# One decoder layer stack on one core: the FFN's jobs of a row moved one tile earlier in every engine's order

## The chip, the cores and the metric

The kernel runs on one core of a Trainium2 chip. The time is that of the device, in microseconds, from one launch. Lower is better.

## The reference

The input x is 4 sequences of 512 tokens with 128 features. Cut to what matters:

```python
x = x + attn(layernorm(x))                # one head, causal
x = x + xattn(ctx, ctx, layernorm(x))     # 16 heads of 8, feature map exp(z), exp(-z)
y = layernorm(x)
for i in range(6):                        # L0_ffn
    y = attn_layer(shift_tokens(y), Wqkv[i], q_scale[i], k_scale[i], Wo[i]) + y
    y = ffn_layer(shift_tokens(y), ln_g[i], ln_b[i], W1[i], b1[i], W2[i], b2[i]) + y
return x + y
```

`attn_layer` has 16 heads of 64: q and k are normalised over a head, rotated by tables, and attend in windows of 32 tokens that see the window before. `ffn_layer` normalises, projects 128 features up to 2 x 341, multiplies one half with gelu of the other, and projects back to 128. `shift_tokens` moves half of the features by one token.

## The kernel before

Two parts follow each other in one program. `front` computes the two attentions of the first lines. `stack` runs the six layers. Its unit is a tile of 128 tokens; four tiles are a row (one sequence in one layer). There are 24 rows and 96 tiles, numbered through all layers, so that tile 16 begins layer 1.

Each engine has its own program, a loop `rounds(body)` that calls `body(it, j, t)` with t = 4 it + j. A body lists jobs by hand: each is a call for a tile at some distance (`project(t, 0)`, `attend(t - 4)`) or for a row (`ffn_gate(it - 2, 1)`) that only issues when j has a given value. A job waits on semaphores for its data and for the reader of the buffer that it will write; the list is the only order on an engine. "The tile" of a body below is its t.

The jobs of one tile of attention, by engine:

- TensorE: `transpose_x`, six projections `project(t, 0..5)` of 512 columns, three matmuls each, into banks 0 and 1 in turn, `transpose_q`, `transpose_k`, `scores`, `transpose_prob`, `attend`, `out_proj`. The transposes share banks 2 and 3, `attend` uses 6 and 3.
- ScalarE: copies out of PSUM (`shift_x`, `store_q`, `store_k`, `store_values`, `store_prob`, `store_att`, `copy_x`), squares, and exponentials of the scores.
- VectorE: `cos_part` and `sin_part` (the tables times the projections), `square_sum`, `root_step` 0 to 7 (the reciprocal roots, a chain of eight small instructions that wait for one another), the mask, maximum, difference, `prob_sum` and `prob_inv`, and `add_attention` at the end of the body. Root steps 4 and 5 (lines 1611 and 1613) read `root_c` twice from SBUF.
- GpSimd: `normalise` (times the root, line 1475), `rotate` (line 1467), `normalise_prob` in two halves (line 1483), `low_x` (line 1459).

The jobs of a row's FFN: `shift_row` on SP copies the row into `f_x` with four DMAs; `ffn_statistics` on VectorE, and the four variances join the root chain of one tile (36 columns instead of 32); `normalise_ffn` on GpSimd; `ffn_transpose`, `ffn_normT`, `low_ffn`; three gates and three values (`ffn_gate`, `ffn_value`, three matmuls each), gelu and bias on ScalarE (line 1407 and 1415), three products on GpSimd (line 1509), `ffn_out` (24 matmuls) and `add_ffn`. `ffn_transpose`, `ffn_out`, `out_proj`, `transpose_x` and the up-projections share bank 7; `bank_turn` makes each wait for the reader of the one before. So `ffn_out` waits for `add_attention` of the same body.

SP's queue is a list too: for tile t it loads the next layer's weights when their last reader is done (`load_next` in parts 0, 1 and 2 for wq, wk and wv at the last tile of a layer, `load_ffn` and `load_w2` at the tenth), then `shift_row`, then `shift_values(t)`, which waits for the scores of the tile before:

```python
                last = at == BATCH * GPB - 1 and layer + 1 < DEPTH
                if last:
                    load_next(layer, 0)
                    load_next(layer, 1)
                if (t - -1) % GPB == 0 and (t - -1) // GPB >= 2:
                    shift_row((t - -1) // GPB - 2)
```

## Time and profile before

| | |
|---|---|
| median of 3 runs | 1751.12 us (1750.76 to 1751.89) |
| the profiled execution, its time | 1758.74 us |
| its span, first to last instruction | 1756.9 us |
| mean granted TensorE clock | 0.972 |
| busy: TensorE, VectorE | 1622.8 us (92%), 1540.4 us (88%) |
| busy: GpSimd, ScalarE | 1367.8 us (78%), 1292.5 us (74%) |
| chain that ended last, by engine | PE 53%, DVE 22%, issue 11%, ACT 6%, DMA 4%, SPq 3% |

Times in the rows are microseconds from the span's start unless marked ns. PE is TensorE, DVE VectorE, ACT ScalarE, POOL GpSimd, SP the sync engine. Busy is the time in which an engine works on an instruction; the end of a matmul is modelled, so a busy TensorE is not one at its peak.

### The profile page before, as it was taken

What the parts mean: (1) busy time and instruction counts of PE and PEld (TensorE: products, weight loads), DVE (VectorE), ACT (ScalarE), POOL (GpSimd) and SP (SyncE); (2) the same over time, 40 slices, a digit from 0 to 9 for tenths busy, and PEclk for the clock granted to TensorE, in tenths of its full rate; (3) what the DMA queues carried; (4) which work ended last, traced back from release to release, by engine and by line L of the source; (5) the groups of instructions that cost most, each with busy time, mean ns of one, the idle gap of its engine ahead of it and who ended that gap; (6) DMA issues with size and microseconds to landing.
All of it is one profiled execution on the core that took longest, in us unless ns stands there. A gap on an engine that the chain in (4) does not pass through costs nothing.

```text
span 1756.9 us, 65116 instructions
## 1 busy us (share of the span) xinstructions
PE 1622.8 (92%) x26583; PEld 1329.5 (76%) x26583; DVE 1540.4 (88%) x3027; ACT 1292.5 (74%) x2473; POOL 1367.8 (78%) x972
## 2 busy tenths in 40 slices
PE   6678869999999999999999999999999999999996
PEld 4445548878788888888887888887888887888875
DVE  5578879999899999899999899998999998999971
ACT  3456657787787788678777877877877787787773
POOL 4445668788888888888888888887888888888863
PEclk8779999999999999999999999999999999999998
DMA  3734311111311213221113112103122122112111
GB/s 106 263 128 174 115 44 47 44 41 36 113 45 40 56 45 89 60 53 42 46 41 116 42 47 59 44 26 113 44 54 55 41 81 59 41 45 61 32 36 55
DMA packets 81083, 117.70 MB, mean 67 GB/s; under 512 B 41691, under 2 KB 55188, under 8 KB 80660
## 3 DMA queue, kind: packets, MB, share of 16 engines
q1 hardware_dynamic: 80210, 113.27, 21.9%
q8 instruction: 214, 3.51, 0.8%
q14 instruction: 81, 0.66, 0.1%
q10 hardware_dynamic: 578, 0.26, 0.1%
HBM read 38.72 MB, written 21.32 MB: 34 GB/s over the span
## 4 chain that ended last, share of the span: by engine, by line
PE 53%; DVE 22%; issue 11%; ACT 6%; DMA 4%; SPq 3%; POOL 1%; ACTq 0%; DVEq 0%; POOLq 0%
PE banks L1221 6%; PE banks L1208 6%; PE banks L1124 5%; PE banks L1170 5%; PE banks L1266 4%; PE banks L1126 4%; PE banks L1125 4%; DMA low<-w_low 4%; PE banks L1183 3%; DVE ssq L1576 3%; DVE qk_c L1558 3%; PE banks L1148 3%; PE banks L1138 3%; DVE qk_s L1569 2%; DVE banks L1625 2%
## 5 line engine op out<-in xcount | busy, mean ns | idle before, releaser
L1467 POOL TENSOR_TENSOR qk_c<-qk_c,qk_s 128x1024 f32<-128x1024 f32 x192 | 459.8, 2395 | 144.2 <-DVE qk_s L1569 142.5
L1475 POOL TENSOR_TENSOR qk_c<-qk_c,nrm 128x1024 f32<-128x1024 f32 x192 | 362.5, 1904 | 39.0 <-DVE nrm L1617 39.0
L1124 PE MATMUL banks<-high,xT 128*128 128x512 f32 x576 | 277.6, 482 | 32.9 <-DMA low<-w_low 17.0
L1379 ACT COPY pbd<-banks 64x512 f32<-64x512 f32 x192 | 112.0, 583 | 261.2 <-PE banks L1183 261.2
L1558 DVE TENSOR_TENSOR qk_c<-banks,rot 128x512 f32<-128x512 f32 x384 | 261.8, 682 | 29.7 <-ACT sq L1335 29.3
L1569 DVE TENSOR_TENSOR qk_s<-banks,rot 128x512 f32<-128x512 f32 x384 | 261.3, 681 | 0.0
L1335 ACT ACTIVATE sq<-banks 128x512 f32<-128x512 f32 x384 | 231.2, 632 | 3.9 <-PE banks L1126 3.4
L1576 DVE TENSOR_REDUCE ssq<-sq 128x16 f32<-128x1024 f32 x192 | 232.1, 1209 | 0.0
L1126 PE MATMUL banks<-high,xT 128*128 128x512 f32 x576 | 229.5, 399 | 0.0
L1125 PE MATMUL banks<-low,xT 128*128 128x512 f32 x576 | 227.5, 395 | 0.0
L1483 POOL TENSOR_TENSOR prob<-prob,pinv 128x512 f32<-128x512 f32 x192 | 200.2, 1044 | 34.6 <-DVE pinv L1653 31.5
L1208 PE MATMUL banks<-pbd,v_back 128*64 128x64 f32 x3072 | 189.3, 225 | 6.8 <-issue 2.0
L1208 PEld LDWEIGHTS banks<-pbd,v_back 128*64 128x64 f32 x3072 | 163.2, 138 | 40.0 <-issue 40.0
L1221 PEld LDWEIGHTS banks<-wo,attT 128*128 128x128 f32 x1536 | 185.2, 191 | 10.1 <-issue 1.1
L1221 PE MATMUL banks<-wo,attT 128*128 128x128 f32 x1536 | 187.1, 275 | 0.8 <-ACT f_v L1415 0.4
L1208 PE MATMUL banks<-pbd,v_own 128*64 128x64 f32 x3072 | 185.6, 222 | 0.0
L1208 PEld LDWEIGHTS banks<-pbd,v_own 128*64 128x64 f32 x3072 | 163.7, 138 | 0.0
L1124 PEld LDWEIGHTS banks<-high,xT 128*128 128x128 f32 x576 | 110.1, 191 | 70.0 <-DVE qk_s L1569 21.8
L1645 DVE TENSOR_REDUCE psm<-prob 128x16 f32<-128x1024 f32 x96 | 116.6, 1214 | 38.8 <-ACT prob L1369 38.8
L1170 PE MATMUL banks<-kT,qT 64*32 64x64 f32 x12288 | 143.3, 225 | 4.0 <-issue 4.0
L1345 ACT COPY v_own<-banks 128x512 f32<-128x512 f32 x192 | 116.3, 606 | 40.9 <-PE banks L1126 40.8
L1170 PEld LDWEIGHTS banks<-kT,qT 64*32 64x32 f32 x12288 | 127.2, 105 | 19.7 <-issue 19.7
(158 smaller groups left out, 3797.6 us busy)
## 6 DMA issues: line engine op xcount, KB each, us to landing
v_back<-v_own SPq DMA_DIRECT2D x96, 384.0 KB, 3.7
front_raw<-in_L_ffn_Wqkv_dram SPq DMA_DIRECT2D x18, 512.0 KB, 5.5
v_back<-v_own SPq DMA_DIRECT2D x72, 128.0 KB, 2.4
w_high<-high SPq DMA_DIRECT2D x15, 512.0 KB, 2.7
w_low<-low SPq DMA_DIRECT2D x15, 512.0 KB, 4.1
high<-w_high SPq DMA_DIRECT2D x15, 512.0 KB, 5.3
low<-w_low SPq DMA_DIRECT2D x15, 512.0 KB, 6.9
wo<-in_L_ffn_Wo_dram SPq DMA_DIRECT2D x6, 512.0 KB, 5.3
```

The source lines that it names most:

```text
L1124: pe.matmul(bank[n % 2][:, :], xT[:, 1, lo:lo + P], w_hi[:, col:col + 512], start=True, stop=False)
L1125: pe.matmul(bank[n % 2][:, :], xT[:, 0, lo:lo + P], w_lo[:, col:col + 512], start=False, stop=False)
L1126: pe.matmul(bank[n % 2][:, :], xT[:, 0, lo:lo + P], w_hi[:, col:col + 512], start=False, stop=True).then_inc(s[("proj0", "proj1")[n % 2]], 1)
L1170: last = pe.matmul(bank[4 + hp][o:o + WIN, P * c + 64 * half_w:P * c + 64 * half_w + 64], qT[r, pair, WIN * w:WIN * w + WIN], kT[r, pair, ...
L1208: last = pe.matmul(dst[64 * hp:64 * hp + 64, :, wpar, :], v, pbd[:, 4 * hp + pair // 2, :, q0:q0 + WIN], start=True, stop=True)
L1221: last = pe.matmul(bank[7][:, 0:D], attT[:, c, :], wo[:, t // (BATCH * GPB) % 2, c, :], start=(c == 0), stop=(c == PAIRS - 1))
L1335: act.activation(sq[:, n % 2, :], bank[n % 2][:, :], ACT.Square).then_inc(s["sqr"], 1)
L1467: pool.tensor_tensor(x, x, qk_s[:, kind, :], ALU.add).then_inc(s["rotd"], 1)
L1475: pool.tensor_tensor(x, x, bcast(nrm[:, t % 2, HEADS * kind:HEADS * (kind + 1)], 2, DH), ALU.mult).then_inc(s[("qn", "kn")[kind]], 1)
L1558: dve.tensor_tensor(qk_c[:, t % 2, kind, 512 * half:512 * half + 512].rearrange("p (h d) -> p h d", d=DH), bank[n % 2][:, :].rearrange("p ...
L1569: dve.tensor_tensor(dst[:, :, ::-1, :], b, bcast(table(t, 2 * kind + 1).rearrange("p (r d) -> p r d", r=2), 1, 8), ALU.mult).then_inc(s["a ...
L1576: dve.tensor_reduce(ssq[:, t % 2, HEADS * kind:HEADS * (kind + 1)], sq[:, :, :].rearrange("p n (h d) -> p (n h) d", d=DH), AX.X, ALU.add). ...
```

## The change

All jobs of a row's FFN are called one tile earlier on every engine, and so are the loads of the FFN's weights on SP (at tile 8 of a layer instead of 9). In the body of a row's tiles with j = 0, 1, 2, 3:

| | before | after |
|---|---|---|
| TensorE | value 1, value 2; out, transpose; value 0, gate 0; gate 1, gate 2 | out, transpose; value 0, gate 0; gate 1, gate 2; value 1, value 2 |
| VectorE | -; statistics; add_ffn; - | statistics; add_ffn; -; - |
| GpSimd | products 1, 2; norm, low; -; product 0 | norm, low; -; product 0; products 1, 2 |

Value 0 stands before `project(t, 0)` instead of behind it. The root chain that carries the variances is now that of the last tile before (`norm_tile`), which runs in the body with j = 0. For the very last row `normalise_ffn`, `low_ffn` and the products are done by VectorE (`last_norm`, `last_low`, `last_product`) instead of GpSimd.

Beside it the order inside the bodies changes. TensorE: the first half of `transpose_k` moves ahead of `attend`, `transpose_x` ahead of `project(t, 2)`. ScalarE: `store_att` ahead of `store_values`, `squares` ahead of `store_k` and of `store_q`, `copy_x` between the halves of `store_prob`. VectorE: `square_sum(t - 1, 1)` (and the statistics) ahead of `prob_sum`, root step 0 ahead of `prob_inv`, root step 7 ahead of `cos_part(t, 0)`. GpSimd: `low_x` ahead of the second rotation. SP: `load_next(layer, 2)` ahead of `shift_values`. In the front `normalise_row(b + 1, 0)` stands ahead of a block of statistics.

```diff
@@ front, VectorE
+            if b < BATCH - 1:
+                normalise_row(b + 1, 0)
             if b == 2:
                 dve.wait_ge(s_att, 2 * GPB)
                 dve.wait_ge(s_pa, GPB * b + GPB)
                 statistics(stream, 0, 2 * GPB, bank[6])
-            if b < BATCH - 1:
-                normalise_row(b + 1, 0)
@@ which tile's roots carry the variances
+    def norm_tile(r):
+        return GPB * (r + 2) - 1
+
     def norm_row(t):
 
-        r = t // GPB - 2
-        return r if t % GPB == 0 and row_on(r) else None
+        r = (t + 1) // GPB - 2
+        return r if (t + 1) % GPB == 0 and row_on(r) else None
@@ SP
-                if layer > 0 and at == 9:
+                if layer > 0 and at == 8:
...
-                shift_values(t)
                 if last:
                     load_next(layer, 2)
+                shift_values(t)
@@ TensorE
             attend(t - 4)
             project(t - 1, 4)
-            transpose_k(t - 2, 0)
             project(t - 1, 5)
-            if j == 0:
-                ffn_value(it - 3, 1)
             if j == 3:
+                ffn_value(it - 2, 1)
+            if j == 1:
+                ffn_value(it - 2, 0)
+            if j == 2:
                 ffn_gate(it - 2, 1)
             project(t, 0)
-            if j == 2:
-                ffn_value(it - 2, 0)
             transpose_k(t - 2, 1)
             project(t, 1)
             out_proj(t - 4)
             transpose_prob(t - 3, 0)
             scores(t - 2)
-            if j == 1:
+            if j == 0:
                 ffn_out(it - 3)
             transpose_prob(t - 3, 1)
+            transpose_x(t + 2)
             project(t, 2)
-            transpose_x(t + 2)
             transpose_q(t - 1, 0)
             transpose_q(t - 1, 1)
             project(t, 3)
+            if j == 3:
+                ffn_value(it - 2, 2)
             if j == 0:
-                ffn_value(it - 3, 2)
+                ffn_transpose(it - 2)
             if j == 2:
+                ffn_gate(it - 2, 2)
+            if j == 1:
                 ffn_gate(it - 2, 0)
-            if j == 1:
-                ffn_transpose(it - 2)
-            if j == 3:
-                ffn_gate(it - 2, 2)
+            transpose_k(t - 1, 0)
@@ ScalarE
-            exponentials(t - 3, 1)
-            if j == 3:
+            if j == 2:
                 store_gate(it - 2, 0)
+            store_att(t - 4, 0)
             store_values(t - 1, 0)
-            store_att(t - 4, 0)
             store_att(t - 4, 1)
             store_values(t - 1, 1)
...
+            squares(t, 0)
             store_k(t - 2, 0)
...
             store_prob(t - 3, 0)
+            copy_x(t + 3)
             store_prob(t - 3, 1)
             shift_x(t + 2)
+            squares(t, 2)
             store_q(t - 1, 0)
             store_q(t - 1, 1)
...
             exponentials(t - 2, 0)
+            exponentials(t - 2, 1)
@@ GpSimd
             normalise(t - 1, 0)
-            if j == 1:
+            if j == 0:
                 normalise_ffn(it - 2)
             normalise(t - 1, 1)
+            if j == 3:
+                ffn_product(it - 2, 1)
             rotate(t, 0)
             if j == 0:
-                ffn_product(it - 3, 1)
-            if j == 1:
                 low_ffn(it - 2)
+            if j == 2:
+                ffn_product(it - 2, 0)
+            low_x(t + 3)
+            rotate(t, 1)
             if j == 3:
-                ffn_product(it - 2, 0)
-            rotate(t, 1)
+                ffn_product(it - 2, 2)
             normalise_prob(t - 2, 0)
-            low_x(t + 3)
             normalise_prob(t - 2, 1)
-            if j == 0:
-                ffn_product(it - 3, 2)
@@ VectorE, the last row's own jobs, and the order
+        def last_norm(r):
+            if r != NIT - 1:
+                return
+            t = norm_tile(r)
+            dve.wait_ge(s["nr"], roots_to(t))
+            for j in range(GPB):
+                last = dve.tensor_scalar(f_n[:, j, :], f_x[:, j, :], mv[:, j, 0:1],
+                                         nrm[:, t % 2, NROOT + j:NROOT + j + 1], ALU.subtract, ALU.mult)
+            last.then_inc(s["f3"], 1)
...
-            if j == 2:
+            if j == 1:
                 add_ffn(it - 3)
...
+            square_sum(t - 1, 1)
+            if j == 0:
+                ffn_statistics(it - 2)
             prob_sum(t - 3)
-            square_sum(t - 1, 1)
+            root_step(t - 1, 0)
             prob_inv(t - 3)
-            if j == 1:
-                ffn_statistics(it - 2)
-            root_step(t - 1, 0)
             root_step(t - 1, 1)
...
             root_step(t - 1, 6)
+            root_step(t - 1, 7)
             cos_part(t, 0)
-            root_step(t - 1, 7)
             sin_part(t, 0)
             add_attention(t - 4)
             cos_part(t, 1)
+            if j == 0:
+                last_norm(it - 2)
+            if j == 1:
+                last_low(it - 2)
+            if j == 2:
+                last_product(it - 2, 0)
+            if j == 3:
+                last_product(it - 2, 1)
+                last_product(it - 2, 2)
```

## Rows read from the trace of the kernel before

**Rows 1.** Busy us of PE, PEld, DVE, ACT, POOL by stretch; last: 20 rows.

```profile
443.22:505.70 62.48, 59.28 (x1076) 50.15 (x1066) 56.96 (x107) 48.81 (x95) 52.24 (x37) 1.00 0.30 89
...
938.59:1001.38 62.79, 59.24 (x1074) 50.12 (x1066) 57.18 (x107) 48.80 (x95) 52.12 (x37) 1.00 0.30 88
1062.39:1123.53 61.14, 59.54 (x1075) 50.13 (x1066) 57.09 (x107) 48.81 (x95) 52.22 (x37) 1.00 0.20 53
...
1432.63:1496.34 63.71, 60.59 (x1044) 51.23 (x1034) 56.80 (x107) 48.60 (x94) 52.18 (x37) 0.97 0.29 87
443.22:1679.87 1236.65, 1194.63 (x21100) 1006.98 (x21090) 1144.03 (x2121) 976.35 (x1877) 1043.36 (x719) 1.00 0.21 57
```

**Rows 2.** VectorE in order of time, an ordinary row: start, us, what [idle before].

```profile
1062.39 1.21 DVE L1576 TENSOR_REDUCE ssq<-sq 128x16 f32<-128x1024 f32 x1
...
1071.26 1.22 DVE L1645 TENSOR_REDUCE psm<-prob 128x16 f32<-128x1024 f32 x1 [1.15 <-ACT prob L1369]
...
1077.17 1.21 DVE L1576 TENSOR_REDUCE ssq<-sq 128x16 f32<-128x1024 f32 x1
...
1087.22 0.81 DVE L1668 BATCH_NORM_STATS2 st<-f_x 128x6 f32<-128x128 f32 x4
...
1088.90 0.17 DVE L1593 TENSOR_SCALAR banks<-mv 128x4 f32<-128x4 f32 x1 [0.46 <-DVE mv L1671]
...
1089.89 1.25 DVE L1611 SCALAR_TENSOR_TENSOR banks<-root_c 128x36 f32<-128x36 f32 x1
...
1093.38 1.21 DVE L1576 TENSOR_REDUCE ssq<-sq 128x16 f32<-128x1024 f32 x1
...
1103.00 1.22 DVE L1645 TENSOR_REDUCE psm<-prob 128x16 f32<-128x1024 f32 x1 [0.58 <-ACT prob L1369]
...
1108.98 1.21 DVE L1576 TENSOR_REDUCE ssq<-sq 128x16 f32<-128x1024 f32 x1
...
1123.53 1.21 DVE L1576 TENSOR_REDUCE ssq<-sq 128x16 f32<-128x1024 f32 x1
```

**Rows 3.** Groups by line and shape: busy us, mean ns of one, idle before.

```profile
L1407 ACT ACT_TABLE_LOAD x23 | 29.5, 1283 | 0.4
...
L1613 DVE SCALAR_TENSOR_TENSOR banks<-root_c 128x36 f32<-128x36 f32 x22 | 22.2, 1010 | 0.0
...
L1613 DVE SCALAR_TENSOR_TENSOR banks<-root_c 128x32 f32<-128x32 f32 x74 | 21.2, 287 | 0.0
```

**Rows 4.** GpSimd in order of time, the same row.

```profile
1089.81 1.28 POOL L1509 TENSOR_TENSOR f_h<-f_h,f_v 85x512 f32<-85x512 f32 x1
...
1094.04 3.13 POOL L1492 TENSOR_SCALAR f_n<-f_x,mv,nrm 128x128 f32<-128x128 f32 x4
```

**Rows 5.** TensorE in order of time: a layer's start, the ordinary row.

```profile
963.15 0.50 PE L1124 MATMUL banks<-high,xT 128*128 128x512 f32 x1 [2.58 <-DMA low<-w_low]
...
1092.92 2.94 PE L1266 MATMUL banks<-w,f_h 128*128 128x128 f32 x24 [1.41 <-DVE stream L1660]
```

**Rows 6.** VectorE in the last two tiles, which have no low_x.

```profile
1662.53 1.09 DVE L1613 SCALAR_TENSOR_TENSOR banks<-root_c 128x32 f32<-128x32 f32 x1
...
1676.94 0.19 DVE L1613 SCALAR_TENSOR_TENSOR banks<-root_c 128x32 f32<-128x32 f32 x1
```

**Rows 7.** SP's last f_x; DMA in 40 slices of 938:955, then of 1062:1079.

```profile
947.71 0.89 SPq L1052 DMA_DIRECT2D f_x<-stream  x1
...
DMA  0000105705989879997989999999995320000001
...
DMA  0000109229699993100000000000000000000100
```

**Rows 8.** The front: all engines from 53.8 us.

```profile
53.87 1.12 DVE L778 TENSOR_SCALAR front_xn<-stream,front_mv,front_lw 128x128 f32<-128x128 f32 x4
...
55.04 0.48 PE L419 MATMUL banks<-ident,front_xn 128*128 128x128 f32 x1 [5.78 <-DVE front_xn L778]
```

**Rows 9.** VectorE in the tail.

```profile
1736.36 2.49 DVE L1692 TENSOR_TENSOR v_own<-v_own,stream 128x512 f32<-128x512 f32 x4
```

More of the change, by code:

```diff
@@ L966, in roots_to @@
     def roots_to(t):
-        return max(0, min(t, TILES - 1) + 1) + sum(1 for r in range(NIT - 2, NIT) if GPB * (r + 2) <= t)
+        return max(0, min(t, TILES - 1) + 1) + (1 if t >= norm_tile(NIT - 1) else 0)
     def slot(t):
@@ L1418, in body @@
         def body(it, j, t):
-            exponentials(t - 3, 1)
-            if j == 3:
+            if j == 2:
                 store_gate(it - 2, 0)
+            store_att(t - 4, 0)
             store_values(t - 1, 0)
-            store_att(t - 4, 0)
             store_att(t - 4, 1)
             store_values(t - 1, 1)
-            if j == 0:
-                store_value(it - 3, 1)
             if j == 3:
+                store_value(it - 2, 1)
+            if j == 1:
+                store_value(it - 2, 0)
+            if j == 2:
                 store_gate(it - 2, 1)
+            squares(t, 0)
             store_k(t - 2, 0)
-            if j == 2:
-                store_value(it - 2, 0)
-            squares(t, 0)
             store_k(t - 2, 1)
@@ L1436, in body @@
             store_prob(t - 3, 0)
+            copy_x(t + 3)
             store_prob(t - 3, 1)
             shift_x(t + 2)
+            squares(t, 2)
             store_q(t - 1, 0)
             store_q(t - 1, 1)
-            squares(t, 2)
             squares(t, 3)
+            if j == 2:
+                store_gate(it - 2, 2)
+            if j == 3:
+                store_value(it - 2, 2)
             if j == 0:
-                store_value(it - 3, 2)
-            if j == 1:
                 ffn_normT(it - 2)
-            copy_x(t + 3)
-            if j == 3:
-                store_gate(it - 2, 2)
             exponentials(t - 2, 0)
+            exponentials(t - 2, 1)
         rounds(body)
@@ L1485, in normalise_ffn @@
         def normalise_ffn(r):
-            if not row_on(r):
+            if not 0 <= r < NIT - 1:
                 return
-            t = GPB * (r + 2)
+            t = norm_tile(r)
             pool.wait_ge(s["nr"], roots_to(t))
@@ L1496, in low_ffn @@
         def low_ffn(r):
-            if not row_on(r):
+            if not 0 <= r < NIT - 1:
                 return
@@ L1503, in ffn_product @@
         def ffn_product(r, c):
-            if not row_on(r):
+            if not 0 <= r < NIT - 1:
                 return
@@ L1524, in body @@
             normalise(t - 1, 0)
[L1525 removed]
+            if j == 0:
                 normalise_ffn(it - 2)
             normalise(t - 1, 1)
+            if j == 3:
+                ffn_product(it - 2, 1)
             rotate(t, 0)
             if j == 0:
[L1530 to L1531 removed]
                 low_ffn(it - 2)
+            if j == 2:
+                ffn_product(it - 2, 0)
+            low_x(t + 3)
+            rotate(t, 1)
             if j == 3:
[L1534 to L1535 removed]
+                ffn_product(it - 2, 2)
             normalise_prob(t - 2, 0)
[L1537 removed]
             normalise_prob(t - 2, 1)
[L1539 to L1540 removed]
         pool.memset(xT[:, :, 0:1].bitcast(F32), 0.0).then_inc(s["zeroed"], 1)
@@ L1682, in add_ffn, with last_low, last_product @@
             dve.tensor_tensor(x, b, x, ALU.add).then_inc(s["fadd"], 1)
+        def last_norm(r):
+            if r != NIT - 1:
+                return
+            t = norm_tile(r)
+            dve.wait_ge(s["nr"], roots_to(t))
[3 more added lines that the diff above has]
+            last.then_inc(s["f3"], 1)
+        def last_low(r):
+            if r != NIT - 1:
+                return
+            dve.wait_ge(s["f4"], r + 1)
+            dve.tensor_tensor(f_nT_lo[:, :], f_n[:, :, :].rearrange("p j d -> p (j d)"), f_nT[:, :].bitcast(F32),
+                              ALU.subtract).then_inc(s["f5"], 1)
+        def last_product(r, c):
+            if r != NIT - 1:
+                return
+            m = FCH[c][1]
+            dve.wait_ge(s["fg"], 3 * r + c + 1)
+            dve.wait_ge(s["fv"], 3 * r + c + 1)
+            dve.tensor_tensor(f_h[0:m, c, :], f_h[0:m, c, :], f_v[0:m, c % 2, :], ALU.mult).then_inc(s["fh"], 1)
         def sum_rows():
@@ L1697, in body @@
             score_mask(t - 3)
-            if j == 2:
+            if j == 1:
                 add_ffn(it - 3)
@@ L1723, in body @@
             cos_part(t, 1)
+            if j == 0:
+                last_norm(it - 2)
+            if j == 1:
+                last_low(it - 2)
+            if j == 2:
+                last_product(it - 2, 0)
+            if j == 3:
+                last_product(it - 2, 1)
+                last_product(it - 2, 2)
         rounds(body)
```

2 lines of the change are left out of this document (removed).

## The prediction

> **What bounds the kernel now.** I read the busy time in stretches of one row first, then the order of instructions on VectorE, GpSimd and TensorE inside one row, and last the DMA queue and the two ends. A row is four tiles. From the start of the second layer to the last attention tile the 20 rows take 1236.65 us, of which TensorE is busy 97% and VectorE 93% [rows 1]. Five of them begin a layer; they take 62.48 (the first) to 63.71 us (the last), 318.35 together. The other 15 share 918.3 us, 61.2 us each. So a layer's start costs about 2.4 us over an ordinary row, 12 us in all. In an ordinary row of 61.14 us TensorE is busy 59.54 and VectorE 57.09: both are near their limit, and nothing else is near (GpSimd 52.22, ScalarE 48.81) [rows 1]. What can be won lies in the few waits of these two.
>
> VectorE's row shows them [rows 2]. The four tiles take 14.78, 16.21, 15.60 and 14.55 us (from one ssq start that opens a tile to the next). The first has a wait of 1.15 us for ScalarE's exponential, the third one of 0.58; the second has 0.46 behind the moments, and a root step that takes 1.25 us instead of 0.2. The rest of the waits are shorter, for ScalarE's squares. Without waits a bare tile is 14.78 - 1.15 = 13.6 us. The 1.25 us is no arithmetic: the step that works on root_c alone takes 287 ns with 32 columns and 1010 ns with 36, in the one tile of four that carries the FFN's variances [rows 3]. In that tile GpSimd runs a product f_h of 1.28 us over it (1089.81 to 1091.09) [rows 4]. TensorE waits 1.41 us in the same place, because ffn_out shares bank 7 with the attention sum, which stands at the end of VectorE's tile [rows 5].
>
> **The change, part by part.** The FFN jobs keep their work and move as a group, so TensorE, ScalarE and GpSimd issue the same instructions in a row; what changes is which wait each meets.
>
> VectorE. The second square sum goes ahead of the probability sum. It costs nothing (its squares are long there) and fills the waits of 1.15 and 0.58 us [rows 2]. The statistics go between square sum and probability sum: their work, 1088.90 - 1087.22 - 0.46 = 1.2 us, stays, the 0.46 us behind them goes. The seventh root step now stands right behind the sixth and has to wait for its end, some 0.23 us between starts instead of 0.1, so about 0.1 us more a tile; the first root step between probability sum and reciprocal gives the same back. ScalarE's squares before the key copy remove most of the short ones.
>
> The contention moves as well. GpSimd's low_x no longer lies between the two halves of normalise_prob. The root steps on root_c run right behind the reciprocal, as those halves do. Today low_x follows the first half, and the step mostly slips through (the mean of 287 ns with 32 columns [rows 3]). The last two tiles have no low_x and show the two halves back to back: once the step takes 1.09 us (1662.53), once 0.19 (1676.94) [rows 6]. So the price is 0 or 0.9 us a tile. In the tile with 36 columns I take 0.9 us, since the mean of 1010 ns says that such a step normally loses; in the other three I take a quarter to a half of the time, as the mean of 287 against 190 ns and the two cases say: 0.3 us each. Upper bound: 0.9 in all. The Trainium skill (SBUF — State Buffer, section "SBUF: two separate sides") says that whichever of the two starts first holds the shared ports for its whole instruction; by that the step would always lose, since the second half starts first, and the sum would be that of the second rival. The case of 1676.94 contradicts it here, that of 1662.53 agrees.
>
> VectorE's new row: 4 x 13.6 + a later start of the step behind the first half, 4 x 0.2 + statistics and variances 1.3 + add_ffn 0.6 + contention 0.9 + 3 x 0.3 = 58.9 us.
>
> TensorE. Its row of work is 59.5 us. The wait before ffn_out stays, since statistics, widened root steps and ffn_out move together; it shrinks from 1.41 to about 0.8, because the second square sum's filled wait and the lost 0.46 bring the attention sum forward. The table load for gelu (1.28 us, once a row, and as much for the return to exp [rows 3]) delays store_values as before; TensorE meets it in two tiles, but its up-projection in front of project(t, 0) covers half. Row: 59.5 + 0.8 + 0.1 = 60.4 us. That exceeds VectorE's 58.9, so TensorE sets it. K's first transpose now stands before attend, some 2.8 us earlier; it needs GpSimd's second normalise, which follows the FFN's four pieces of 3.13 us from 1094.04 [rows 4] and one of its own of 1.9, so today about 1099.1, when TensorE begins attend (6.6 us after ffn_out's 1092.92 [rows 5]). Now the roots end 0.6 us earlier against the attention sum that frees ffn_out, since two products of the next tile stand between them. That is the cover, and it is thin; if it is gone, attend is what is late next. The value projection before project(t, 0) needs low_ffn and has about 1 us of cover by the same count.
>
> GpSimd's products move into its own waits (it is idle 8.9 us of the row [rows 1]): the first two lie before a rotation that waits for VectorE anyway, the last under the statistics.
>
> Ordinary rows: 61.2 - 60.4 = 0.8. Tiles 8 to 95 have FFN work beside them, 22 rows: -17.6 us.
>
> **The loads at a layer's start.** Here a gain becomes a wait. shift_row issues f_x on SP behind the loads of the next wq and wk. In an ordinary row DMA traffic ends in the 17th of 40 slices of 1062 to 1079, about 1069.2, 6.8 us into the tile. At a layer's start the last f_x is issued at 947.71, and traffic ends only in the 33rd slice of 938 to 955, about 952.0 [rows 7]. The statistics used to come 25 us into that pair of tiles. Now they come behind the second square sum. That is 7.65 + 1.13 = 8.8 us into the tile (the psm of the first tile starts 8.87 us in, 1.15 + 0.07 of it wait [rows 2], and the square sum takes its place), 947.4 in a tile that starts at 938.59. VectorE, with roots, sines and the next tile behind it, waits some 5 us, the landing's message included. TensorE is soon out of work as well, since transpose_prob needs the reciprocal behind the same wait. Five layer starts: +25 us. Against it the load of wv no longer stands behind shift_values, and TensorE's 2.58 us for it (963.15 [rows 5]) go, with all of the 12 us of today's excess. Net +13 us. The FFN weights are asked for a tile earlier, as they are used; no change.
>
> The first eight tiles have no FFN: only contention and order, +1 us.
>
> **The two ends.** In the front, the normalisation of row 3 stood behind statistics that wait 1.75 us and run 4.6 us; TensorE waits 5.78 us for it [rows 8]. It now fills that wait. TensorE then meets the next dependency, the attention sum behind the statistics: -2.7 us. At the end the last row's normalise, low part and products go from GpSimd to VectorE: 3.13 us [rows 4] against 1.12 (four such in the front [rows 8]), 1.28 against 0.62 (a quarter of 2.49 [rows 9]), and once more for the last product. With bank 7 free earlier (ffn_out of the row before is issued a tile sooner) that is 2.2 + 0.6 + 0.6, and 0.6 for one tile less of tail: -4 us.
>
> **Sum.** -17.6 + 13 + 1 - 2.7 - 4 = about -10 us. The rows are of one execution of 1758.74 us (span 1756.9, 1.84 around it), which becomes 1748; it stood 7.6 above the median of the runs, 1751.12, so the same difference gives 1741 us.
>
> **Rivals.** First, the change does not reach its aim in ordinary rows: the waits reappear elsewhere, since two engines at 97% and 93% feed each other, and the row stays 61.2. Then 13 + 1 - 6.7 = +7, 1758 us. For it speaks that VectorE's spare time is only 1.5 us a row; against it that the filled waits (1.15, 0.46, 0.58) are plain. Second, on the other side and by one mechanism: the root step loses to the second half of normalise_prob in every tile. It decides from three of four tiles on: VectorE's row becomes 58.9 + 3 x 0.6 = 60.7, with the half microsecond that it waits in turn 61.2 or more, and the first eight tiles lose 0.9 each: +7 + 13 - 6.7 = +14, 1765 us. Third, the tiles pack better than I think (contention stays rare and the wait before ffn_out vanishes): a row of 59.4, -40 + 13 + 1 - 6.7 = -32, 1719 us. Against it stands TensorE's own 59.5.
>
> **Chances.** Forecast (1732 to 1749) 0.43, first rival 0.17, second 0.21, third 0.14, else 0.05. A measurement of this kernel can tell about 0.2%, 3.5 us, from no change. Faster by more 0.56, within it 0.14, slower by more 0.30. Unknown costs run from 1719 to 1765; eight times in ten 1723 to 1765.
>
> **What the next profile would show.** Right: statistics with a DMA wait of about 5 us five times and none elsewhere; psm waits near zero; ordinary rows of 60.4; ffn_out still waiting for the attention sum; no wait on low<-w_low at wv; 36-column step about 1 us, 32-column step 0.3 to 0.5 in the mean. Wrong: a 32-column mean near 1.1 us (second rival); TensorE waiting on GpSimd's qk_c before K's transpose, or on f_nT_lo (first rival); f_x landing before the statistics at a layer's start (13 too much in my sum).

## The result, and the profile after

The changed kernel takes 1768.88 us (median of 4 runs, 1767.56 to 1769.96) beside 1750.94 of the kernel before on the same chip: a ratio of 1.0095, with a 95% interval of 1.0078 to 1.0113. It is 17.9 us slower, where the forecast was 1741 and the range ended at 1765. Its profiled execution took 1767.56 us, a span of 1765.7. Its lines in the stack stand three below those of the listing before (L1576 is now L1579, L1613 is L1616, L1660 is L1663).

Busy time in the same stretches as in [rows 1]: the first row of the second layer, that of the fourth, an ordinary row, and the 20 rows together.

```profile
442.39:510.09 67.70, 61.05 (x1068) 51.70 (x1065) 59.38 (x107) 49.40 (x95) 51.72 (x36) 0.95 0.27 82
942.85:1009.90 67.05, 61.63 (x1124) 52.09 (x1118) 60.17 (x108) 49.99 (x96) 51.79 (x36) 0.97 0.27 83
1319.29:1379.76 60.47, 59.20 (x1024) 49.99 (x1010) 58.51 (x107) 48.90 (x94) 52.27 (x38) 1.00 0.21 54
442.39:1688.70 1246.31, 1194.31 (x21093) 1012.66 (x21090) 1181.07 (x2122) 986.66 (x1877) 1039.37 (x718) 0.99 0.20 56
```

The 20 rows take 9.7 us more than before. The five that begin a layer take 67.7, 66.6, 67.1, 66.8 and 67.4 us, 335.6 together, against 318.4: 17.2 us lost. The other 15 share 910.7, 60.72 each against 61.22: 7.5 us won. TensorE's busy time is that of before (1194.3 and 1194.6), VectorE's has grown by 37 us (1181.1 against 1144.0), although it has the same work. The granted TensorE clock is 0.95 to 0.97 in all five rows that begin a layer and 1.00 in the others: in each of the five it stands at the lower of its two levels for 3.4 us, once for 6.8.

The waits, as line, releaser, total us, times, longest.

```profile
DVE st L1671 <- DMA f_x<-stream: 34.6, 6, 6.7
DVE stream L1663 <- PE banks L1224: 29.3, 32, 8.2
PE banks L1186 <- POOL prob L1486: 23.0, 7, 5.5
...
PE banks L1127 <- DMA low<-w_low: 6.7, 5, 1.8
```

The waits of [rows 2] are gone (psm 38.8 to 3.5 us in all, the cosine products for ScalarE's squares 29.3 to 1.6), and TensorE's wait for loads fell from 17.0 us in ten to 6.7 in five. In their place VectorE waits for f_x, and TensorE for the probabilities behind it. A layer's start, on VectorE and on SP, in order of time:

```profile
942.85 1.21 DVE L1579 TENSOR_REDUCE ssq<-sq 128x16 f32<-128x1024 f32 x1
...
950.48 1.21 DVE L1579 TENSOR_REDUCE ssq<-sq 128x16 f32<-128x1024 f32 x1
957.68 0.87 DVE L1671 BATCH_NORM_STATS2 st<-f_x 128x6 f32<-128x128 f32 x4 [5.99 <-DMA f_x<-stream]
...
964.80 1.21 DVE L1579 TENSOR_REDUCE ssq<-sq 128x16 f32<-128x1024 f32 x1
```

```profile
945.93 0.54 SPq L1004 DMA_DIRECT2D high<-w_high  x1
...
947.92 0.77 SPq L1004 DMA_DIRECT2D low<-w_low  x1
948.79 0.69 SPq L1052 DMA_DIRECT2D f_x<-stream  x1
...
952.40 0.89 SPq L1055 DMA_DIRECT2D f_x<-stream  x1
```

f_x is issued behind 2 MB of weights and is there at 957.7, 14.8 us into a tile that asks for it at 8.8. That tile takes 21.95 us instead of the 15.88 of an ordinary row.

Now the ordinary row's first tile, VectorE and then GpSimd:

```profile
1319.29 1.21 DVE L1579 TENSOR_REDUCE ssq<-sq 128x16 f32<-128x1024 f32 x1
...
1328.05 0.86 DVE L1671 BATCH_NORM_STATS2 st<-f_x 128x6 f32<-128x128 f32 x4
...
1330.50 0.24 DVE L1656 RECIPROCAL pinv<-psm 128x16 f32<-128x16 f32 x1
...
1331.35 0.59 DVE L1614 SCALAR_TENSOR_TENSOR banks<-root_c 128x36 f32<-128x36 f32 x1
1331.85 1.09 DVE L1616 SCALAR_TENSOR_TENSOR banks<-root_c 128x36 f32<-128x36 f32 x1
1332.85 0.18 DVE L1618 SCALAR_TENSOR_TENSOR nrm<-banks,nrm 128x36 f32<-128x36 f32 x1
...
1335.17 1.21 DVE L1579 TENSOR_REDUCE ssq<-sq 128x16 f32<-128x1024 f32 x1
```

```profile
1329.43 1.28 POOL L1512 TENSOR_TENSOR f_h<-f_h,f_v 85x512 f32<-85x512 f32 x1
1330.83 2.04 POOL L1486 TENSOR_TENSOR prob<-prob,pinv 128x512 f32<-128x512 f32 x2
```

VectorE is idle for 0.2 us in all of this tile. The reciprocal releases GpSimd's two halves of normalise_prob at 1330.83; the first ends about 1331.85, the second 1332.87. VectorE's step 4 (L1614) starts inside the first half and ends with it; step 5 (L1616) ends with the second. Steps that need 0.2 us last 0.6 and 1.1. Grouped by shape (busy us, mean ns of one, idle before), against 287 and 1010 ns for step 5 in [rows 3]:

```profile
L1614 DVE SCALAR_TENSOR_TENSOR banks<-root_c 128x32 f32<-128x32 f32 x73 | 53.0, 725 | 2.5
L1616 DVE SCALAR_TENSOR_TENSOR banks<-root_c 128x32 f32<-128x32 f32 x73 | 46.0, 630 | 0.0
L1616 DVE SCALAR_TENSOR_TENSOR banks<-root_c 128x36 f32<-128x36 f32 x23 | 25.0, 1087 | 0.0
L1614 DVE SCALAR_TENSOR_TENSOR banks<-root_c 128x36 f32<-128x36 f32 x23 | 13.5, 587 | 0.8
```

From the start of step 4 to the end of step 5 the four tiles of a row take 1.59, 1.90, 1.15 and 0.90 us, 5.5 together, against 0.49, 1.43, 0.58 and 0.51, 3.0, before (means of 22 rows). In the first tile both steps are held in all 22 rows. So they are in the second in 21 of 22, where GpSimd is later: its rotation (L1470) holds step 4, the first half step 5. In the third and fourth the first half starts 0.46 us ahead of step 4 in every row; step 5 becomes ready as that half ends, and it slips in ahead of the second in 12 and 18 rows (0.74 us for both steps), is held in the other 10 and 4 (1.64 us).

Which engine sets a tile is read from the idle time of each. The four tiles of this row, with the busy time of PE, PEld, DVE, ACT and POOL:

```profile
1319.29:1335.17 15.88, 15.09 (x310) 12.29 (x294) 15.67 (x35) 11.82 (x24) 13.46 (x10) 1.00 0.22 54
1335.17:1350.93 15.76, 15.41 (x219) 13.71 (x220) 15.41 (x27) 11.45 (x22) 14.74 (x13) 1.00 0.34 91
1350.93:1365.28 14.35, 14.26 (x267) 11.89 (x253) 13.72 (x26) 12.76 (x25) 11.66 (x9) 1.00 0.10 30
1365.28:1379.76 14.48, 14.44 (x273) 12.10 (x270) 13.71 (x25) 12.87 (x25) 12.41 (x9) 1.00 0.14 39
```

In the mean of the 15 ordinary rows TensorE is idle for 0.76, 0.45, 0.09 and 0.07 us in the four tiles, VectorE for 0.22, 0.54, 0.41 and 0.55. So VectorE sets the first tile, TensorE the third and the fourth; in the second neither stands out.

### The profile page after: what moved, and what is told of

Its sections match the earlier page's. It is cut to its first block, busy times and chain, and to the rows that moved or that the text cites. A ratio compares the mean times of both kernels' runs of the same rounds, so it can differ in the third digit from the quotient of the medians.

```text
span 1765.7 us, 65107 instructions
## 1 busy us (share of the span) xinstructions
PE 1619.1 (92%) x26583; PEld 1332.0 (75%) x26583; DVE 1589.4 (90%) x3028; ACT 1304.5 (74%) x2473; POOL 1355.7 (77%) x964
## 4 chain that ended last, share of the span: by engine, by line
PE 54%; DVE 28%; issue 10%; POOL 4%; SPq 2%; ACT 2%; DMA 1%; DVEq 0%; ACTq 0%; POOLq 0%
PE banks L1211 7%; PE banks L1224 6%; PE banks L1127 6%; PE banks L1129 4%; PE banks L1128 4%; DVE qk_c L1561 4%; DVE ssq L1579 4%; PE banks L1269 4%; PE banks L1173 4%; DVE qk_s L1572 4%; PE banks L1141 3%; PE banks L1151 3%; PE banks L1186 3%; DVE banks L1628 2%; DVE smax L1634 2%
## 5 line engine op out<-in xcount | busy, mean ns | idle before, releaser
L1470 POOL TENSOR_TENSOR qk_c<-qk_c,qk_s 128x1024 f32<-128x1024 f32 x192 | 459.7, 2394 | 157.8 <-DVE qk_s L1572 156.9
L1127 PE MATMUL banks<-high,xT 128*128 128x512 f32 x576 | 271.0, 470 | 24.7 <-DVE qk_s L1572 13.0
L1338 ACT ACTIVATE sq<-banks 128x512 f32<-128x512 f32 x384 | 239.1, 623 | 24.4 <-PE banks L1129 14.3
L1579 DVE TENSOR_REDUCE ssq<-sq 128x16 f32<-128x1024 f32 x192 | 232.0, 1208 | 0.0
L1129 PE MATMUL banks<-high,xT 128*128 128x512 f32 x576 | 229.9, 399 | 0.0
L1211 PEld LDWEIGHTS banks<-pbd,v_back 128*64 128x64 f32 x3072 | 156.5, 138 | 19.1 <-issue 19.1
L1127 PEld LDWEIGHTS banks<-high,xT 128*128 128x128 f32 x576 | 109.6, 190 | 75.3 <-issue 28.2
L1211 PEld LDWEIGHTS banks<-pbd,v_own 128*64 128x64 f32 x3072 | 156.9, 138 | 0.0
L1186 PE MATMUL banks<-ident,prob 128*128 128x128 f32 x768 | 121.5, 282 | 23.5 <-POOL prob L1486 23.0
L1129 PEld LDWEIGHTS banks<-high,xT 128*128 128x128 f32 x576 | 109.5, 190 | 25.7
```

The costliest lines, as they stand in the source:

```text
L1127: pe.matmul(bank[n % 2][:, :], xT[:, 1, lo:lo + P], w_hi[:, col:col + 512], start=True, stop=False)
L1129: pe.matmul(bank[n % 2][:, :], xT[:, 0, lo:lo + P], w_hi[:, col:col + 512], start=False, stop=True).then_inc(s[("proj0", "proj1")[n % 2]], 1)
L1211: last = pe.matmul(dst[64 * hp:64 * hp + 64, :, wpar, :], v, pbd[:, 4 * hp + pair // 2, :, q0:q0 + WIN], start=True, stop=True)
L1338: act.activation(sq[:, n % 2, :], bank[n % 2][:, :], ACT.Square).then_inc(s["sqr"], 1)
L1470: pool.tensor_tensor(x, x, qk_s[:, kind, :], ALU.add).then_inc(s["rotd"], 1)
L1579: dve.tensor_reduce(ssq[:, t % 2, HEADS * kind:HEADS * (kind + 1)], sq[:, :, :].rearrange("p n (h d) -> p (n h) d", d=DH), AX.X, ALU.add). ...
```

## The experiments

Each was timed in five rounds against the kernel before unless it says otherwise. "Layer start" and "ordinary row" are means over a profile, from the ssq that opens a tile on VectorE to that of four tiles later: 67.1 and 60.7 us in the changed kernel; 63.7 and 61.2 before.

**e1, copies between the loads.**

```diff
                 if last:
                     load_next(layer, 0)
-                    load_next(layer, 1)
                 if (t - -1) % GPB == 0 and (t - -1) // GPB >= 2:
                     shift_row((t - -1) // GPB - 2)
                 if last:
+                    load_next(layer, 1)
                     load_next(layer, 2)
```

> The changed kernel (1768.9 us), with one order altered on SyncE at the end of a layer: the four copies of the residual rows into f_x are issued after the load of the query weights and before those of the key and value weights, instead of behind the first two loads. In the trace of the changed kernel the statistics of the first tile of a layer wait 6.0 us for f_x, which lands behind 2 MB of weights, and that tile takes 22.2 us where the same tile of other rows takes 15.9. Theory of the late rows: with 1 MB ahead of them the rows land about 4 us sooner, the tile falls to about 18, and five layer starts give back 17 to 20 us: 1750. The key weights, landing later, are wanted only in the next tile. Theory of the shared port (the blocked root steps are what made the kernel slower): nothing of it is touched here, 1769 within 3.

Measured: 1750.59 us, ratio 0.9994 (0.9978 to 1.001). The 18 us of the whole loss are back. The layer start is 63.5 us, the wait for f_x 18.8 us in six (34.6 before this edit). At the same layer's start:

```profile
948.85 0.87 DVE L1671 BATCH_NORM_STATS2 st<-f_x 128x6 f32<-128x128 f32 x4 [3.95 <-DMA f_x<-stream]
```

The expected gain held. The wait shrank but did not go.

**e2, copies ahead of all loads.**

```diff
-                if last:
-                    load_next(layer, 0)
-                    load_next(layer, 1)
                 if (t - -1) % GPB == 0 and (t - -1) // GPB >= 2:
                     shift_row((t - -1) // GPB - 2)
                 if last:
+                    load_next(layer, 0)
+                    load_next(layer, 1)
                     load_next(layer, 2)
```

> As the run before, but the four copies into f_x go ahead of all three loads of weights. Theory of the late rows: VectorE's wait for f_x goes altogether, but the query weights are issued 4.5 us later, and TensorE, which waits 1.8 us for them now, would wait about 6 at its first projection of the layer; so the gain is smaller than with the copies in the middle, 5 to 15 us in all: 1754 to 1764. Theory of the shared port: 1769 within 3.

Measured: 1752.84 us, 1.0002 (0.9982 to 1.0021), just below the expected 1754 to 1764; a layer start takes 64.0 us. No wait for f_x is left among the costlier ones; TensorE's for the query weights has grown instead:

```profile
PE banks L1126 <- DMA low<-w_low: 16.7, 5, 3.8
```

One queue carries what two engines want at nearly the same moment; whoever goes second waits. The order q, f_x, k, v was the better of the two, by less than the measurement tells.

**e9, and issued sooner.** As e1, and the shifted values of the layer's last-but-one tile go behind the loads.

```diff
-                shift_values(t)
+                if last:
+                    shift_values(t - 1)
+                if not (at == BATCH * GPB - 2 and layer + 1 < DEPTH):
+                    shift_values(t)
```

> The changed kernel with the copies into f_x behind the query weights alone, as in the run with the copies between the loads, and in addition the shifted values of the last-but-one tile of a layer issued behind all three loads instead of ahead of the first. The query weights are then issued as soon as the last tile's projection has read the old ones, and the copies follow about 3.5 us sooner than there. There VectorE still waited 18.8 us in six waits for f_x and TensorE 7 to 8 for the query weights, and a layer start took 63.5 us against 60.8 of an ordinary row. Theory of the late rows: both waits go, layer starts fall to about 61, another 10 to 14 us: 1736 to 1741. Rival: the wait is one for DMA bandwidth and moves on to the key weights, the next to land: 1748 to 1753.

Measured: 1732.74 us, 0.9881 (0.9863 to 0.99), 36 us under the changed kernel and below the expected 1736 to 1741. shift_values(t - 1) had been waiting for the last scores with the query weights behind it. The first copy is now issued 5 us sooner in the tile, and the statistics do not wait for it:

```profile
927.85 0.69 SPq L1052 DMA_DIRECT2D f_x<-stream  x1
...
935.72 0.86 DVE L1674 BATCH_NORM_STATS2 st<-f_x 128x6 f32<-128x128 f32 x4
```

```profile
926.96:987.43 60.47, 59.22 (x1060) 50.17 (x1046) 58.53 (x108) 49.26 (x95) 52.33 (x38) 1.00 0.28 84
```

That is a layer's start, and it takes what an ordinary row takes (60.5 us in the mean of the five). So the late loads cost the changed kernel 6.6 us a layer, 33 in five. The rival, a wait moved on to the key weights, is out.

**e3, low_x back.**

```diff
-            low_x(t + 3)
             rotate(t, 1)
...
             normalise_prob(t - 2, 0)
+            low_x(t + 3)
             normalise_prob(t - 2, 1)
```

> The changed kernel with one instruction moved back on GpSimd: low_x again between the two halves of normalise_prob. In the changed kernel steps 4 and 5 of the root take 1.59, 1.90, 1.15 and 0.90 us together in the four tiles of a row, against 0.49, 1.43, 0.58 and 0.51 in the kernel before: 2.5 us of VectorE more a row. Theory of the shared port: those 2.5 us are on the path, the steps fall back to about 0.5 in most tiles, and 22 rows give 20 to 50 us back: 1720 to 1750. Theory of the late rows: TensorE sets the ordinary row (60.5 us), the time of the steps falls the same way, and the kernel stays at 1769 within 5.

Measured: 1760.82 us, 1.0058 (1.0036 to 1.0081). By the ratios that is 6.5 us under the changed kernel: outside both expectations (20 to 50; within 5), nearer the second. Step 5 falls to 497 and 527 ns:

```profile
L1616 DVE SCALAR_TENSOR_TENSOR banks<-root_c 128x32 f32<-128x32 f32 x73 | 36.3, 497 | 0.0
L1616 DVE SCALAR_TENSOR_TENSOR banks<-root_c 128x36 f32<-128x36 f32 x23 | 12.1, 527 | 0.0
```

In the first tile of a row the two steps give back 0.59 us (1.59 to 1.00), and that tile is shorter by exactly that (15.90 to 15.31). TensorE's idle time in that tile falls from 0.76 to 0.15. In the second they give back 0.37, and the tile does not move (15.99, 16.12), nor do the third and the fourth. So the contention is on the path, in one tile of four.

**e10, both repairs.** e9 with the edit of e3.

> The run before with low_x again between the two halves of normalise_prob. Putting low_x back in the changed kernel gave 8 us (1768.9 to 1760.8), with ordinary rows at 60.4 instead of 60.8. If contention and late rows are separate causes, the two gains add up: 6 to 8 us under the run before, 1729 to 1734. If the gain of low_x came out of the layer starts, where GpSimd was late for the first tile, it goes with the wait for f_x: within 2 us of the run before.

Measured: 1724.77 us, 0.984 (0.982 to 0.9859), 8.0 us under e9 on the same chip; the expected 1729 to 1734 was missed because e9 itself came out lower. The two causes are separate and their gains add. This version beats the kernel before by 1.6%. GpSimd and VectorE at the place in question:

```profile
1301.14 1.04 POOL L1489 TENSOR_TENSOR prob<-prob,pinv 128x512 f32<-128x512 f32 x1
1302.14 0.46 POOL L1465 TENSOR_TENSOR xs_part<-stream,xs_part 128x128 fp32r<-128x128 f32 x1
1302.56 1.04 POOL L1489 TENSOR_TENSOR prob<-prob,pinv 128x512 f32<-128x512 f32 x1
```

```profile
1301.65 0.59 DVE L1617 SCALAR_TENSOR_TENSOR banks<-root_c 128x36 f32<-128x36 f32 x1
1302.16 0.50 DVE L1619 SCALAR_TENSOR_TENSOR banks<-root_c 128x36 f32<-128x36 f32 x1
```

low_x, 0.46 us long, opens the gap in which step 5 gets through before the second half begins.

**e4, the shift alone undone.** All FFN jobs one tile later on every engine, as in the kernel before, with every other move kept (each job's "j" raised by one, "it - 2" to "it - 3" where it wraps).

```diff
-            if j == 0:
+            if j == 1:
                 ffn_statistics(it - 2)
...
-                if layer > 0 and at == 8:
+                if layer > 0 and at == 9:
```

> The changed kernel with the shift alone undone: every job of a row's FFN on TensorE, ScalarE, GpSimd and VectorE one tile later, the load of the FFN weights with them, and all other moves kept (root steps, square sum, low_x, the key transpose, exponentials, copies, the front, the last row on VectorE, the value weights ahead of the shifted values). Theory of the late rows: f_x has a tile more to land; a layer start costs about 2.5 us over an ordinary row as in the kernel before, not 6.6: 20 us less in five, and the 4.0 us of the attention's run-out come back: 1745. Theory of the shared port: the blocked steps stay, so the time stays above 1762.

Measured: 1747.43 us, 0.9974 (0.9956 to 0.9991). The layer start costs 61.5 us, no more than this kernel's ordinary row of 61.4: with a tile more to land, f_x is never waited for. The blocked steps stayed (5.3 us in the row), so the "above 1762" of the contention theory is refuted as a main cause.

**e8, unshifted with low_x back.** The edits of e4 and e3 together.

> The unshifted kernel (1747.4) with low_x again between the halves of normalise_prob. If the contention is worth about 8 us there too, 1739 to 1741. If in the unshifted kernel TensorE sets the tile with the statistics (16.7 us there, 15.9 with the shift), the blocked steps are hidden, and it stays at 1745 to 1748. Against the shifted kernel with both repairs (1724.8) it says what the shift itself is worth once its waits are gone.

Measured: 1738.04 us, 0.9905 (0.9889 to 0.992), just below the first expectation. Beside e10's 0.984 it prices the shift itself: with its waits repaired it wins 11 (ratios) to 13 us (medians), without the repair (e4 against the changed kernel) it loses 21.

**e11, value weights first, alone on the kernel before.**

```diff
-                shift_values(t)
                 if last:
                     load_next(layer, 2)
+                shift_values(t)
```

> The kernel before with one move of the change alone: SyncE issues the load of the next layer's value weights ahead of the shifted values of the layer's last tile, not behind them. In the traces with the move no wait for a value weight is left, without it TensorE waits 15 to 17 us in ten waits for loads, and a layer start takes 63.3 to 63.7 us against 61.0 of an ordinary row. Theory: those waits are on the path, the five layer starts fall to about 61.5, and the time to 1751 - 11 = 1740. Rival: the wait is replaced by one for the query weights or for f_x, which now lands with three loads around it: 1747 to 1751.

Measured: 1744.42 us, 0.9944 (0.9927 to 0.996): 9.4 us won, against 11 expected. The layer start is 61.2 us beside an ordinary row of 61.2. By the medians the time lies between the two expectations (1740; 1747 to 1751), nearer the first.

**e5, the front move alone on the kernel before.**

```diff
+            if b < BATCH - 1:
+                normalise_row(b + 1, 0)
             if b == 2:
...
                 statistics(stream, 0, 2 * GPB, bank[6])
-            if b < BATCH - 1:
-                normalise_row(b + 1, 0)
```

> The kernel before with one move of the change alone: in the front, normalise_row(b + 1, 0) ahead of the statistics of the first eight tiles. Theory that the move is worth what was forecast: TensorE's wait of 5.8 us for it goes in part, the first tile of the stack starts 2.7 us sooner (in the trace of the changed kernel 4.2), and the time is 2.7 to 4.2 us under the kernel before: 1748. Rival: the front is hidden behind its loads and the start of the first tile only scatters from execution to execution (227.5 to 230.6 us in five traces with the move): 1751 within 1.

Measured: 1752.4 us, 0.9996 (0.998 to 1.0011): nothing. TensorE in the front of the changed kernel, where [rows 8] had one wait of 5.78 us:

```profile
50.23 1.11 PE L419 MATMUL banks<-ident,front_xn 128*128 128x128 f32 x4 [2.39 <-DVE front_xn L778]
55.40 1.62 PE L456 MATMUL banks<-front_va,qk_s 128*128 128x128 f32 x6 [3.20 <-DVE stream L796]
```

The wait is split: 3.4 us less for the normalised row, 3.0 more for the attention sum, which VectorE now reaches later.

**e6, the last row's jobs back on GpSimd.** In normalise_ffn, low_ffn and ffn_product:

```diff
-            if not 0 <= r < NIT - 1:
+            if not row_on(r):
```

and last_norm, last_low and last_product return for every row.

> The changed kernel with the last row's jobs (its norm, its low parts, its three products) back on GpSimd, all else as changed. In the trace of the changed kernel the stretch from the last add of attention to the end takes 27.9 us, in that of the kernel before 31.95. Theory: those 4 us are VectorE's doing, and the kernel loses them: 1773. Rival: they come from the shift (the last row of the FFN standing otherwise to the run-out of the attention), and the time stays at 1769 within 1.5.

Measured: 1775.81 us, 1.0125 (1.0103 to 1.0146). By the ratios 5.2 us more than the changed kernel; in the traces the stretch from the last attention sum to the end goes from 27.8 to 32.5 us. The theory holds; the granted clock there is 0.82 and 0.72, and what part of the 4.7 us is the clock's was not tried.

**e0, the kernel before, profiled again** (one run).

> The kernel before, as it is, profiled again: its first profile is of an execution of 1758.7 us, its median is 1751. Theory of scatter in the front: the first tile of the stack starts at 228 to 231 us instead of 234.3, rows of the stack are the same within 0.2 us, and the run-out is 77 to 80 us. Rival: the front move does gain 3 to 4 us and the start stays at 234.

Measured: 1750.14 us. The first tile of the stack starts at 228.2 us, not at 234.3; its layer starts take 63.1 us and its ordinary rows 61.2, against 63.7 and 61.2 in the first profile. From the last tile's ssq to the end it takes 75.5 us, less than the 77 to 80 expected (77.1 in the first profile). So the 4.2 us by which the changed kernel seemed to start sooner (230.1) were scatter of that one execution: over all traces of this study it starts between 224.4 and 234.3.

**e12, reciprocal behind root step 5.** On top of e10:

```diff
             root_step(t - 1, 0)
-            prob_inv(t - 3)
             root_step(t - 1, 1)
...
             root_step(t - 1, 5)
+            prob_inv(t - 3)
             root_step(t - 1, 6)
```

> The version with both repairs (1724.8 us) and prob_inv on VectorE behind root step 5 instead of between steps 0 and 1. GpSimd's normalise_prob, which waits for prob_inv alone, can then not begin before steps 4 and 5 are done. Theory of the shared port, with VectorE setting the two tiles of a row in which it is never idle: steps 4 and 5 fall to about 0.4 us in every tile (1.00, 1.53, 0.84 and 0.80 now), the first two tiles are shorter by 0.6 and up to 1.1 us, and 22 rows give up to 20 us: 1705 to 1718. Rival: GpSimd's halves come 1.1 us later, TensorE's transposes of prob wait for them, and the row stays at 59.9: 1722 to 1730.

Measured: 1746.13 us, 0.9949 (0.993 to 0.9968), 19 us over e10 by the ratios and above both expectations. The half of the theory that speaks of the steps is right: they need 0.31, 0.62, 0.30 and 0.30 us, and the first tile falls from 15.31 to 14.70. The second tile rises from 16.19 to 17.70, more than the rival allowed. TensorE waits for GpSimd, and VectorE then for TensorE:

```profile
1316.30 0.63 PE L1189 MATMUL banks<-ident,prob 128*128 128x128 f32 x4 [0.84 <-POOL prob L1489]
...
1318.27 2.94 PE L1272 MATMUL banks<-w,f_h 128*128 128x128 f32 x24
```

```profile
1321.26 0.69 DVE L1688 TENSOR_TENSOR stream<-banks,stream 128x512 f32<-128x512 f32 x1 [1.64 <-PE banks L1272]
```

The transposes of prob start 13.8 us into the tile instead of 12.75; ffn_out stands behind them, and add_ffn, third in VectorE's next tile, stops all of VectorE for 1.6 us, in 22 rows (45.5 us with the longest 3.6).

## Why the prediction was wrong

Two steps of the prediction failed most. At the layer starts the mechanism was right and its cost too small: +25 forecast, +33 measured. In the ordinary rows the step "TensorE sets it" was wrong for the first tile of the row, and -17.6 came out as -11. The rest is the two ends, priced at -6.7 together and worth nothing. Term by term, forecast beside measured:

**Layer starts, +25: mis-sized, +33.** The mechanism was right: statistics with a DMA wait, five times. The wait was put at "some 5 us" from a landing 13.4 us into the tile (952.0 in the kernel before). The first copy is issued as far into the tile as before (5.9 and 5.8 us), but lands at 14.8: 6.0 us of wait, 30.4 in the five. The load of the value weights now follows the copies at once (953.4) instead of 8 us behind them; that it takes their bandwidth was not tried. A layer start loses 6.6 us (67.1 against 60.5 in e9). The first tile alone loses 6.2 (22.0 against 15.9), which is the wait; what the lowered clock and TensorE's own waits cost is in the other 0.5. In medians, e9 is 36 us faster than the changed kernel.

**Value weights, -12: nearly right, -9.4 by the medians, -9.8 by the ratio** (e11). With [rows 5]'s wait all of the excess goes. Part of it went with the clock: in the two profiles of the kernel before, the five layer starts with a stretch of 3.4 us at the lower clock took 64.3 us in the mean, the five without 62.5; e11 has no such stretch in any.

**Ordinary rows, -17.6: -11.** The filled waits went as said, but gave 0.5 us a row and not 0.8. "TensorE sets it" is the step that failed. It was drawn from two sums over a row, 58.9 for VectorE and 60.4 for TensorE. But VectorE's work is not spread evenly: the first two tiles carry statistics and add_ffn, 15.9 and 15.8 us long in the row shown. In the first VectorE is idle for 0.2 us and TensorE for 0.8, and e3 shows that VectorE sets it. In the third and fourth the step was right. In the second e3 took 0.37 us from VectorE without effect; what sets it stays open. That the row of 60.7 came out near the forecast's 60.4 is luck in part: the forecast gave TensorE 0.9 us of waits, all around ffn_out; the trace has 1.4 us, 0.8 of it in the first tile, where the longer steps hold VectorE.

**Contention, 0.9 + 3 x 0.3 = 1.8 us in VectorE's row: 4.0.** The unblocked steps of e12 sum to 1.5 us a row, those of the changed kernel to 5.5. I had counted step 5 alone, and mixed the two: the 1.25 us of [rows 2] is step 4 (L1611), the mean of 1010 ns in [rows 3] is step 5 (L1613). Step 4 is held too, and in the first two tiles both nearly always are. By the rule of the Trainium skill (SBUF — State Buffer, "SBUF: two separate sides") whoever starts first holds the shared ports for its whole instruction, and a late step always loses; the trace agrees where a step starts inside a half. At the seam between the halves the step and the second half come within 0.01 us of each other by the trace, and from the same distance step 5 got through in 30 of 44 cases. In all 30 the second half lasts 1.09 to 1.10 us instead of 1.04, so then it is the half that waits. The prediction's case of 1676.94 is one of these and does not contradict the rule, as was written; of the two pairs of halves the second is the longer one:

```profile
1661.51 2.05 POOL L1483 TENSOR_TENSOR prob<-prob,pinv 128x512 f32<-128x512 f32 x2
1675.93 2.10 POOL L1483 TENSOR_TENSOR prob<-prob,pinv 128x512 f32<-128x512 f32 x2
```

What the rule does not tell is who is first there. All this is the second rival's mechanism in some two and a half tiles of four. It is worth 6.5 to 8 us (e3, e10 against e9), not the rival's 24, and alone it would not have made the kernel slower than before: e9 has every blocked step and runs 1.2% faster.

**Front, -2.7: 0** (e5). "TensorE then meets the next dependency" was written down and then priced at 3.1 us too little: the attention sum waited just as long.

**End, -4: 0.** The last row on VectorE is worth 4.7 in the traces (e6), beside 3.4 forecast for it. What the forecast left out is the run-out in front of it, from the last tile's ssq to the last attention sum: 44.7 to 45.4 us in the six traces without the shift (before twice, e4, e5, e8, e11), 49.1, 49.1 and 49.4 in the changed kernel, e6 and e10, and 47.9 in e3. The attention tiles there take 13.7 and 14.4 us between score masks, against 13.5 and 11.7. The up-projections of the last row but one now stand ahead of an attention sum; the last of them hold TensorE's queue:

```profile
1724.89 0.49 PE L1241 MATMUL banks<-f_nT_lo,high 128*128 128x512 f32 x1 [2.76 <-ACT f_h L1410]
...
1726.03 3.25 PE L1224 MATMUL banks<-wo,attT 128*128 128x128 f32 x16
```

The wait is for ScalarE's gate to leave bank 0, and the attention's own product behind it runs 3.25 us instead of the usual 1.95, the clock granted in 1717.91 to 1737.83 being 0.91 in the mean. e3 separates the two: the same wait is there (2.83 us), but the clock granted stays at 1.00, the product runs 2.02 us, and the run-out is 1.3 us shorter. So some 1.3 of the 4 us are the clock, 2.7 the order. In the order, ffn_out (2.94 us) has moved from the last stretch into the one before (11.7 to 14.4 us), and the wait stands where it was; that the wait is all of the 2.7 us is read, not tried.

**First eight tiles, +1:** they take what they took (90.1 us, 89.7 and 90.3 before). The four tiles behind them take 60.7 us instead of 57.7 and 59.2, because FFN work comes a tile sooner: about 2 us that no term had.

Sum of what the terms missed: 8 + 2 + 6.6 + 2.7 + 4 + 1 = 24 us on the forecast's -10 gives +14, of +17.9 measured. The rest lies within the few us by which one profile stands beside its median; the contention is part of the ordinary rows' term and is not counted twice. Beside e0, whose execution took what the median does, the spans differ by 17.4 us, and the parts add up to it: layer starts +20.0, the other 15 rows -6.8, everything ahead of the second layer +2.6, the last tile to the end +1.5. Of the signs written down beforehand, the five DMA waits at the layer starts, the vanished psm waits and the wait of ffn_out were as in the list for "right"; the 32-column mean of 630 ns lies between its 0.3 to 0.5 us and the second rival's 1.1.

## What to carry to other kernels

Moving consumers earlier moves their deadline but not their transfer: before a shift, look for the one place in the period where the queue is full, and move the issue there too. Here the same shift loses 21 us without that and wins 11 to 13 with it. An engine's share over a row says little where its work is lumped: ask tile by tile which engine is idle least, and price a contention, or a filled wait, only in the tiles where that engine is the one it falls on; in the third tile 0.3 us less for the steps (e3) won nothing. A move that clears one wait at the front of a chain should be priced by the next wait behind it, and one that starts a helper engine later (e12) by who queues behind that helper.

## What the runs showed of the hardware

A VectorE step of 0.2 us that meets a GpSimd multiplication of 1.04 us lasts until that one ends (0.59 us behind the first half, 1.09 behind the second), while the multiplication keeps its 1.04 us. Where the step gets in first, the multiplication lasts 1.10. The price falls on the late comer alone. From the issue of its first copy to its landing f_x took 8.9 us with 2 MB of weights issued ahead and 8.4 us with 1 MB; what helped was less the bytes ahead than the issue itself, 1.5 us sooner against the need in e1 and 5 us sooner in e9. The start of the stack, behind a front full of loads, scatters by 10 us between executions (224.4 to 234.3), more than most edits there could win. Two like waits of TensorE, 2.76 us in the changed kernel's run-out and 2.83 in e3's, were followed by different clocks: the lower level for 3.4 us, and 1.00 to the end of the run-out.
